# Attention stage: sine products on GpSimd, sums with a PSUM operand, gates one chunk ahead, and an own bank for the last square parts

**Trace summary.** The page is one execution under the profiler, slowest core; times in us unless marked ns, Lnnn a source line. Parts: engine busy times, 40 slices in busy tenths (PEclk is TensorE's granted clock), DMA queues, the critical chain, the costliest instruction groups (busy, mean ns, idle before and its releaser), DMA issues.

```text
span 325.9 us, 5395 instructions
## 1 busy us (share of the span) xinstructions
PE 256.5 (79%) x1394; PEld 165.4 (51%) x1395; DVE 224.2 (69%) x630; ACT 125.0 (38%) x192; POOL 131.5 (40%) x155
## 2 busy tenths in 40 slices
PE   5739798888856998789684994999969898888850
PEld 1314497777842443322241452456544597777840
DVE  4969666655545665999999997983858276555640
ACT  1410343333300489896980473241120343333300
POOL 8353767777750024327300000000000767777750
PEclk9987999999996999999795797899998999999995
DMA  6895212121004000000000000102040212221000
GB/s 205 286 355 221 70 48 67 56 67 51 20 15 129 0 0 0 0 0 2 0 0 0 0 2 8 59 0 66 0 130 2 71 46 67 60 63 51 20 15 0
DMA packets 18674, 18.33 MB, mean 56 GB/s; under 512 B 4020, under 2 KB 16574, under 8 KB 18400
## 3 DMA queue, kind: packets, MB, share of 16 engines
q1 hardware_dynamic: 14976, 11.80, 11.4%
q0 software_dynamic: 3680, 6.31, 6.6%
HBM read 13.64 MB, written 7.21 MB: 64 GB/s over the span
## 4 chain that ended last, share of the span: by engine, by line
DVE 32%; PE 18%; issue 17%; POOL 11%; ACT 9%; DMA 8%; DVEq 1%; SPq 0%; POOLq 0%; ACTq 0%
DMA rows<-pairs,tok_i 5%; POOL rows L428 4%; POOL out_x L434 4%; DVE num L1203 3%; DVE num L1206 3%; POOL x_rows L434 3%; DVE imb L1195 2%; DVE cs L1191 2%; DVE st L985 2%; PE p_b L677 2%; PE p_b L755 2%; PE p_a L755 2%; ACT cs L596 2%; PE p_m L836 1%; DVE vb L1174 1%
## 5 line engine op out<-in xcount | busy, mean ns | idle before, releaser
L428 POOL DMA_INDIRECT rows<-pairs,tok_i x46 | 48.3, 1049 | 19.6 <-issue 12.8
L677 PE MATMUL p_b<-ones_b 128*128 128x512 bf16 x154 | 43.0, 441 | 10.1 <-DMA xr<-x_rows 6.2
L1078 DVE TENSOR_SCALAR hT<-p_a,b_sb 128x128 f32<-128x128 f32 x96 | 27.0, 344 | 29.8 <-PE p_a L755 29.8
L421 POOL TENSOR_TENSOR val<-val,tile_no 128x368 bf16<-128x368 bf16 x2 | 1.6, 809 | 96.0 <-DVE val L1055 96.0
L539 ACT COPY w_now<-w_sb 128x512 f32 x46 | 28.4, 618 | 27.5 <-issue 19.0
L1078 DVE TENSOR_SCALAR hT<-p_b,b_sb 128x128 f32<-128x128 f32 x88 | 24.8, 344 | 19.8 <-PE p_b L755 19.8
L677 PEld LDWEIGHTS p_b<-ones_b 128*128 128x128 bf16 x154 | 16.8, 113 | 32.1 <-issue 14.7
L457 POOL TENSOR_SCALAR ga<-val,dmix 128x512 f32<-128x512 f32 x4 | 12.6, 3159 | 41.6 <-ACT val L561 33.4
L434 POOL DMA_INDIRECT x_rows<-res,tok_i x23 | 23.3, 1014 | 9.7 <-issue 5.5
L434 POOL DMA_INDIRECT out_x<-res,tok_i x23 | 23.2, 1010 | 9.8 <-issue 5.8
L763 PE MATMUL p_y<-w_sb,hT 128*128 x192 | 25.7, 277 | 1.7 <-DVE hT L1078 1.7
(11 more groups left out here) (226 smaller groups left out, 447.4 us busy)
## 6 DMA issues: line engine op xcount, KB each, us to landing
w_sb<-in_w SPq DMA_DIRECT2D x2, 2048.0 KB, 8.9
pairs<-xn SPq DMA_DIRECT2D x8, 256.0 KB, 3.9
pairs<-xr SPq DMA_DIRECT2D x8, 256.0 KB, 3.9
xr<-in_x SPq DMA_DIRECT2D x4, 256.0 KB, 3.8
xr<-x_rows SPq DMA_DIRECT2D x4, 256.0 KB, 3.7
rows<-pairs,tok_i POOLq DMA_INDIRECT x46, 2.8
cw_sb<-in_conv_w SPq DMA_DIRECT2D x1, 512.0 KB, 4.2
b_sb<-in_b SPq DMA_DIRECT2D x1, 512.0 KB, 8.7
```

What stands on the lines that cost most here:

```text
L428: g_.indirect_dma_start(out=rows[:, b % RING, :, :].rearrange("p i d -> p (i d)"), out_offset=None, in_=pairs[:, :], in_offset=bass.Indire ...
L677: mm(p_b[:, :], ones_b[:, :], ones, start=True, stop=True)
L1078: last = ts(hT[:, r % 2, P * j:P * (j + 1)], p_h[r % 2][:, P * j:P * (j + 1)], b1_sb[:, bass.ds(e, 1), j], 0.0, ALU.add, ALU.max)
```

**Old kernel.**

| | us |
|---|---|
| median of 3 runs (328.62 to 334.18) | 332.89 |
| the profiled execution | 327.69 |
| its span | 325.9 |
| VectorE (DVE) busy in the span | 224.2 |
| TensorE (PE) busy | 256.5 |
| ScalarE (ACT) busy | 125.0 |
| GpSimd (POOL) busy | 131.5 |

**Reference program.**

```python
x_val, x_gate, s_raw = ...            # projections of the normalised x, convolved over 4 tokens
p_w = exp(clip(scale * s_raw)) * time_weight
phi = x_val[..., None] * theta        # theta: 4 angles (M) for each of the 128 features
poly = w[0] + w[1] * x_val - w[2] * x_val**2
num_re = cumsum(p_w * poly * cos(phi)); num_im = cumsum(p_w * poly * sin(phi)); den = cumsum(p_w)
re, im = num_re / max(den, 1e-4), num_im / max(den, 1e-4)
rs = rsqrt((sum(re**2) + sum(im**2)) / (2 * H * M) + 1e-5)      # one per token and head
y = re * rs * norm_re @ W_re + im * rs * norm_im @ W_im
x = x + (y * silu(x_gate)) @ out_proj_w
```

**Patch.** The sine product moves from VectorE to GpSimd. It starts when the cosine product is done. The running sums of both parts now name an unused PSUM tile as their second operand, which the operation `bypass` doesn't read into the result; before, the second operand was the first one again. On VectorE the phase reduction of the next chunk now lies between the cosine sums and the sine sums, and the inverse root and gating of the previous chunk come before the next envelope. On ScalarE the squares come before the next chunk's phases, and the gates are made one chunk ahead. The denominator's term enters the square parts as one wide matmul for each chunk instead of four narrow ones in the sums. The last chunk's square parts go to bank `p_c` and its sums to `p_a`, and both are made inside the last head products. The gated head products alternate between the two halves of `hT`. Some of the matmuls that keep TensorE busy are moved or dropped.

```diff
+        unread = p_t
-        SQS = p_m[:, 3 * P:4 * P]
+        parts_of = lambda c: p_c if c == NG - 1 else p_m
+        sums_of = lambda c: (p_a if c == NG - 1 else p_m)[:, 3 * P:4 * P]
+        ygt_of = lambda c: hT[:, c % 2, :]
 # GpSimd
+            def imag(c):
+                pool.wait_ge(sin_ready, c + 1)
+                pool.wait_ge(re_ready, c + 1)
+                if c >= 1:
+                    pool.wait_ge(im_sums, M * c)
+                g_.tensor_tensor(imb[:, :, :], sn[:, :, :], g_sb.rearrange("p (a m) -> p a m", a=1).broadcast_to([P, M, CH]),
+                                 ALU.mult).then_inc(im_ready, 1)
+            polynomial(0)
+            polynomial(1)
             for c in range(NG):
-                polynomial(c)
+                imag(c)
+                if c + 2 < NG:
+                    polynomial(c + 2)
 # ScalarE
+            gates(1)
             for c in range(NG):
                 if c >= 1:
                     folded_squares(c - 1)
                 if c + 1 < NG:
                     trig(c + 1)
+                squares(c)
+                if c == NG - 1:
+                    folded_squares(c)
+                if c >= 1:
+                    expand_rs(c - 1)
+                if c in (2, 3):
+                    normalise_group(c - 2)
                 if c + 3 < NG:
                     values(c + 3)
                 if c + 2 < NG:
                     phases(c + 2)
                     round_phase(c + 2)
-                if c < 2:
-                    gates(c + 1)
-                squares(c)
-                if c == 3:
-                    gates(3)
-                if c >= 1:
-                    expand_rs(c - 1)
-                if c in (2, 3):
-                    normalise_group(c - 2)
-                if c == 2:
-                    to_free(2 * NG)
-            folded_squares(NG - 1)
+                if c + 2 < NG:
+                    gates(c + 2)
+            to_free(2 * NG)
 # TensorE
             def square_parts(c):
...
+                pe.wait_ge(den2_ready, 1)
+                rows_c = slice(K * c, K * (c + 1))
+                mm(parts_of(c)[0:K, :], ident[rows_c, rows_c], den[rows_c, :], start=True, stop=False)
...
             def square_sums(c):
...
                 for n in range(GT):
-                    mm(SQS[:, K * n:K * (n + 1)], parts[:, t], fold[:, :], start=True, stop=False)
-                    last = mm(SQS[:, K * n:K * (n + 1)], den[rows_c, t], ident[rows_c, rows_c], start=False, stop=True)
+                    last = mm(sums_of(c)[:, K * n:K * (n + 1)], parts[:, P * n:P * (n + 1)], fold[:, :], start=True, stop=True)
             def heads(c):
...
                         if i == M and c >= 1:
                             square_sums(c - 1)
+                        if i == M and c == NG - 1:
+                            square_parts(c)
+                        if i == M + 2 and c == NG - 1:
+                            square_sums(c)
...
             for c in range(NG - 1):
                 heads(c)
-                if c == NG - 2:
-                    project_gates(NG - 1)
                 if c >= 1:
                     spread_rs(c - 1)
+                if c >= 1:
+                    outputs(c - 1)
                 if c + 2 < NG:
+                    project_gates(c + 2)
                     weights(c + 2)
...
             heads(NG - 1)
+            turn(2 * NG)
+            spread_rs(NG - 2)
             pe.wait_ge(gate_ready, NG)
-            keep_warm(8)
-            spread_rs(NG - 2)
-            square_parts(NG - 1)
-            square_sums(NG - 1)
             keep_warm(4)
+            turn(2 * NG + 1)
+            spread_rs(NG - 1)
             outputs(NG - 2)
+            outputs(NG - 1)
             logits(2 * NG)
-            turn(2 * NG + 1)
-            keep_warm(5)
-            spread_rs(NG - 1)
-            keep_warm(2)
-            outputs(NG - 1)
             logits(2 * NG + 1)
-            keep_warm(22)
+            keep_warm(18)
 # VectorE
-                    v.tensor_tensor_scan(num[:, m, :], cs[:, c % 2, m, :], cs[:, c % 2, m, :], carry[:, m, :], ALU.add, ALU.bypass).then_inc(re_sums, 1)
+                    v.tensor_tensor_scan(num[:, m, :], cs[:, c % 2, m, :], unread[:, :], carry[:, m, :], ALU.add, ALU.bypass).then_inc(re_sums, 1)
...
             real(0)
-            imag(0)
-            reduce_phase(1)
             for c in range(NG):
-                running_sums(c)
+                real_sums(c)
+                if c + 1 < NG:
+                    reduce_phase(c + 1)
+                imag_sums(c)
+                if c >= 2:
+                    attend(c - 2)
+                    group_stats(c - 2)
+                if c >= 1:
+                    tail(c - 1, c - 2 if c >= 2 else None)
+                    gate_heads(c - 1)
                 if c + 1 < NG:
                     envelope(c + 1)
                     real(c + 1)
-                    imag(c + 1)
-                if c >= 2:
-                    attend(c - 2)
-                    group_stats(c - 2)
-                if c >= 1:
-                    tail(c - 1, c - 2 if c >= 2 else None)
-                if c + 2 < NG:
-                    reduce_phase(c + 2)
-                if c >= 1:
-                    gate_heads(c - 1)
+                if 1 <= c < NG - 1:
                     scale_heads(c - 1)
             tail(NG - 1, None)
+            scale_heads(NG - 2)
             gate_heads(NG - 1)
+            scale_heads(NG - 1)
             attend(NG - 2)
-            scale_heads(NG - 1)
             group_stats(NG - 2)
```

More of the change, by code:

```diff
@@ L177, in build @@
         earlier = sb("earlier", [P, P])
-        ygt = hT[:, 1, :]
         imb = sb("imb", [P, M, CH])
@@ L292, in build @@
         rsp_done = sem("rsp_done")
+        yg_ready = sem("yg_ready")
         yt_ready = sem("yt_ready")
@@ L621, in folded_squares @@
                 act.wait_ge(parts_done, c + 1)
-                nc.scalar.copy(squares_of(c)[0][:, 0, :], p_m[:, :]).then_inc(parts_ready, 1)
+                nc.scalar.copy(squares_of(c)[0][:, 0, :], parts_of(c)[:, :]).then_inc(parts_ready, 1)
             blocks(0)
@@ L827, in square_parts @@
             def square_parts(c):
-                if c >= 1:
+                if c == NG - 1:
+                    pe.wait_ge(g_ready, NG)
+                elif c >= 1:
                     pe.wait_ge(rs_ready, c)
@@ L835, in square_parts @@
                     for j in range(M):
-                        last = mm(p_m[K * j:K * (j + 1), :], head_mask[:, :], half[:, j, :], start=(i == 0), stop=(i == 1))
+                        last = mm(parts_of(c)[K * j:K * (j + 1), :], head_mask[:, :], half[:, j, :], start=(i == 0 and j > 0), stop=(i == 1))
                 last.then_inc(parts_done, 1)
             def square_sums(c):
-                pe.wait_ge(den2_ready, 1)
+                if c == NG - 1:
+                    pe.wait_ge(val_ready, NG)
                 pe.wait_ge(parts_ready, c + 1)
@@ L843, in square_sums @@
                 for n in range(GT):
-                    t, rows_c = slice(P * n, P * (n + 1)), slice(K * c, K * (c + 1))
-                    mm(SQS[:, K * n:K * (n + 1)], parts[:, t], fold[:, :], start=True, stop=False)
-                    last = mm(SQS[:, K * n:K * (n + 1)], den[rows_c, t], ident[rows_c, rows_c], start=False, stop=True)
+                    last = mm(sums_of(c)[:, K * n:K * (n + 1)], parts[:, P * n:P * (n + 1)], fold[:, :], start=True, stop=True)
                 last.then_inc(sq_done, 1)
@@ L881, in outputs @@
                 for n in range(GT):
-                    last = mm(p_d[:, P * n:P * (n + 1)], ygt[:, P * n:P * (n + 1)], ow_sb[:, :], start=True, stop=True)
+                    last = mm(p_d[:, P * n:P * (n + 1)], ygt_of(c)[:, P * n:P * (n + 1)], ow_sb[:, :], start=True, stop=True)
                 last.then_inc(o_done, 1)
@@ L919, in _ @@
                 heads(c)
-                if c == NG - 2:
-                    project_gates(NG - 1)
                 if c >= 1:
                     spread_rs(c - 1)
-                if c + 2 < NG:
-                    weights(c + 2)
-                if c == 2:
-                    turn(2 * NG)
                 if c >= 1:
                     outputs(c - 1)
-                if c == 0:
-                    project_gates(2)
+                if c + 2 < NG:
+                    project_gates(c + 2)
+                    weights(c + 2)
             heads(NG - 1)
+            turn(2 * NG)
+            spread_rs(NG - 2)
             pe.wait_ge(gate_ready, NG)
-            keep_warm(8)
-            spread_rs(NG - 2)
-            square_parts(NG - 1)
-            square_sums(NG - 1)
             keep_warm(4)
+            turn(2 * NG + 1)
+            spread_rs(NG - 1)
             outputs(NG - 2)
+            outputs(NG - 1)
             logits(2 * NG)
-            turn(2 * NG + 1)
-            keep_warm(5)
-            spread_rs(NG - 1)
-            keep_warm(2)
-            outputs(NG - 1)
             logits(2 * NG + 1)
```

(42 more changed lines are left out.)

**Predicted.** VectorE was taken to bound the attention stage. Savings of 9.2, 2.7 and 4.6 us (16.5 us), against 2 us on ScalarE and 1.5 us on TensorE, netted 13 us from 332.89 us: 320 us, range 313 to 328 us.

**Effect.** New time over old: 0.954, so faster.

The changed kernel takes 314.32 us (median, 313.5 to 316.0) against 330.87 us before in the same comparison: a ratio of 0.954 with a 95% interval of 0.947 to 0.961, so 13 to 18 us faster. The prediction was 320 us, with 313 to 328 us as range. Ratios use executions of the faster state alone, and the profiled executions of the two runs that put the offload alone into the kernel before (333.81 and 327.82 us) were slower than their medians.

The account below looks back on a forecast made before the run.

Parts of the forecast that it names:

- VectorE's work bounds the stage: First sine and cosine products to last attention output: VectorE sets the pace, busy 88.49 of 99 us.
- 9.2 us of products: Four sine products of 2.29 us each leave VectorE, 9.2 us removed.
- VectorE time removed would come off the end almost whole, as long as TensorE keeps up: Attention stage: VectorE savings shorten the kernel almost fully if TensorE, 83.34 us busy, keeps up.
- the prediction's own sum: VectorE savings of 9.2, 2.7 and 4.6 us, together 16.5 us, against 2 and 1.5 us added; net 13 us.
- The 2.7 us for undisturbed cosine sums: Cosine sums in two chunks, 6.13 us beside GpSimd and 4.80 us without; a PSUM operand gives back 2.7 us.
- its way to slower, with 344 us: Sums still collide with GpSimd, four chunks lose 24 us, ending at 344 us; chance of slower by over 2% 0.06.
- 2.7 us a chunk for slowed sums: Slower case, VectorE: each chunk loses 2.7 us in sums slowed by GpSimd.
- product of 8.2 us: Slower case, GpSimd: the sine product runs at the slowed pace of 2.06 us a quarter, 8.2 us.
- 3.4 us a chunk: Slower case, VectorE: each chunk loses 3.4 us waiting.
- The 4.6 us wait for the last square sums: VectorE at the end: own bank and fewer matmuls bring the sums before VectorE asks, removing the 4.6 us wait.
- The product at an estimated 5.1 us, covered by sums and reduction: GpSimd sine product, 5.1 us, hidden behind cosine sums (4.80 us) and the phase reduction (2.3 us more).
- The added 2 us on ScalarE and 1.5 us on TensorE: Rounding after squares delays the third chunk's reduction 2 us; last square parts inside the last head products cost 1.5 us.

Follow-up runs that it names:

- the offload alone: Kernel before with only the sine product moved to GpSimd and the sums' second operand in PSUM, old order, shared bank, late last squares: 330.73 us, ratio 1.005.

**Why the prediction came out on the right side, and where it missed.**

The main cause of the gain, stated outright: VectorE sets the pace of the attention stage, and the change takes 11.1 us of work and 4.0 us of idle time from it, in a stretch that went from 102.35 to 87.30 us. Neither came from the offload by itself. It needed the PSUM operand, without which the changed kernel took 329.58 us where the kernel before took 329.19 us. It needed the rest of the change, the new order above all, without which the offload with the PSUM operand took 330.73 us; the own bank and earlier place of the last squares, which that run lacked too, are worth 3.5 to 7 us of the difference to 314.32 us. What the new place of the phase reduction, ScalarE's order and the gates made ahead give one by one was not measured. TensorE's work in the stretch fell as well (84.74 to 74.69 us, 315 to 268 instructions), but the kernel with its sums' second operand in SBUF has the same 268 and won nothing.

- **That VectorE's work bounds the stage: held, as far as it went.** It was busy for 92.26 of 102.35 us before and for 81.20 of 87.30 us after. With only the product put back on it, the kernel took 321.31 instead of 314.32 us, 7.0 us for 9.2 us of products.
- **That VectorE time removed would come off the end almost whole, as long as TensorE keeps up: right for this change, but its condition was the wrong one.** Here 11.1 us less work went with 15.05 us less time. In the old order, with product moved and operand in PSUM, 11.9 us of work should have gone by the prediction's own sum and the time did not fall (330.73 us). The product there ran beside the phase reduction, the inverse root and the statistics, and three VectorE instructions were held until it ended: 4.62 for 2.28 us, 4.50 for 0.23 us, 3.14 for 0.17 us, 9.6 us in all. With a single wait that holds each product back to the start of its cosine sums, the kernel took 326.17 us, the stretched instructions were back at their own length, and new waits, most of them for ScalarE, took much of the rest: up to the fourth chunk VectorE was idle for 10.5 us, against 3.3 us before and 3.2 us in the changed kernel. So the order does what the prediction's sum had only as a cost: it sets what stands beside the product, and with it ScalarE's results are ready in time. The second is read from the waits: with the phase reduction between the two groups of sums, VectorE waits 0.2 us for the rounding and 0.5 us for the cosine, against 2.8 us for each in the old order with the product held back. No run moved the reduction alone. That the change had the order which the offload needs was luck as far as the sum goes.
- **The 2.7 us for undisturbed cosine sums: right as a difference between the two kernels, far too small as the worth of the PSUM operand.** The sixteen cosine sums went from 21.8 to 19.2 us. But with the operand back in SBUF each group of four is held for about the length of the 4.5 us product, and the kernel loses 15.3 us. The prediction had this as its way to slower, with 344 us; it came to 329.58 us. Its 2.7 us a chunk for slowed sums is what the trace of the kernel before shows for two chunks together (1.3 us each); measured were 4 to 4.6 us a chunk. Its product of 8.2 us took 4.51 to 5.49 us, and VectorE never waited for it, where 3.4 us a chunk had been set down.
- **The 4.6 us wait for the last square sums: the mechanism held, the size was a little off.** 1.1 us of it are left, so 3.5 us were gained. With these squares put back behind the head products in the shared bank, the wait was 5.2 us and the kernel took 320.89 us (316.95 to 321.96 us).
- **The product at an estimated 5.1 us, covered by sums and reduction: held.** It took 4.51 to 4.54 us, and VectorE never waited for it. From 4.52 us here and 1.28 us for a quarter, an estimate of the part that doesn't grow with the size is 0.2 us, and four times 1.28 us counts it four times. The Trainium skill, page "GPSIMD Engine Reference", section 3.1, gives 4.497 us for a GpSimd `tensor_tensor` addition of 2,048 fp32 elements, and the trace agrees, with a multiplication.
- **The added 2 us on ScalarE and 1.5 us on TensorE: too large in the net.** The third chunk's reduction waited 0.2 us for its rounding and was itself stretched by 0.5 us, and the second chunk's cosine sums waited 1.2 us for ScalarE's squares. But other waits went: for the spread of the inverse root (1.7 us before, none after) and half of that for the cosines (1.1 to 0.5 us). For TensorE's part the rows show no wait but 0.2 us for an attention output. The sum forecast 1.1 us less idle time on VectorE (4.6 less 3.5); it was 4.0 us. The forecast of 320 us was 5.7 us too high. Of these, 2.0 us are its start from 332.89 us, where the comparison gave 330.87 us, and 2.1 us are the stretch, which lost 15.05 us and not 13 (2.9 us more idle time and 0.8 us less work went than forecast). The other 1.5 us lie within the spread between executions: the medians differ by 16.5 us, the two profiled executions by 13.9 us.

**What to carry to other kernels.**

Before work is moved to GpSimd, list the VectorE instructions that will stand beside it: the move pays where none of them is held beside it. Here sums with one operand in SBUF and one in PSUM kept their 4.79 us, instructions with two SBUF operands were held, and one SBUF input was no safe mark: a `tensor_scalar` was held, the four statistics instructions (0.87 us) were not. That meant a dummy PSUM operand and a place for the product beside the sums. A short VectorE instruction can cost almost as much as the long GpSimd one beside it (0.23 became 4.50 us), so look in the profile for instructions whose duration is far from the mean of their group, and try holding the GpSimd instruction back before giving the move up. And when the bounding engine is spared work, look at which engine feeds it next: in the old order, with the product held back, VectorE had 11.2 us less work up to the fourth chunk and 7.2 us more idle time, most of it waits for ScalarE.

**What the runs showed that was not expected.**

- A running sum that names the same SBUF tensor twice is held like an instruction with two SBUF operands, although the operation doesn't use the second: four such sums took 8.74 us beside a product of 4.51 us, and 4.79 us with the second operand in PSUM.
- A VectorE `tensor_scalar` with one SBUF input of 128 x 128 was held just the same: 4.50 instead of 0.23 us, from 0.11 us after the product's start to 0.09 us after its end. This agrees with the Trainium skill, page "SBUF — State Buffer", section "Who interferes with whom", which counts `tensor_scalar` among the operations that can enter a mode with two ports and then contend with GpSimd; the trace shows the hold, not the mode.
- The hold goes either way. Where the phase reduction had started first, in the second chunk of the offload alone, it kept its 2.29 us and the product took 6.48 us instead of 4.51 us.
- An added wait on an engine off the path made a kernel 4.6 us faster (330.73 to 326.17 us).
